# A language-model tower on one core: attention's set-up, routing batches, expert weights and the dispatch residual rearranged

**Profile.** How to read it: one execution, slowest core, us unless ns; L and a number is a source line. 1 busy time by engine, 2 the same in 40 slices (tenths; PEclk the granted TensorE clock), 3 DMA queues, 4 the chain that set the end, 5 groups by cost and what they waited for, 6 DMA issues and landing times. The chain is left out here.

```text
span 2930.6 us, 43465 instructions
## 1 busy us (share of the span) xinstructions
PE 2563.0 (87%) x14839; PEld 2024.5 (69%) x14839; DVE 2086.3 (71%) x3542; ACT 1177.1 (40%) x2316; POOL 1517.8 (52%) x1629
## 2 busy tenths in 40 slices
PE   0799888988819999995599999999999589999999
PEld 0566666666619999995365555555555279999999
DVE  6576666666626665563599999999986567777775
ACT  0565555555404333331233333333332145555554
POOL 0555666666551222221567666766754135555556
PEclk9898888888859999997799999999999589999999
DMA  9000000000023222211223232323322854444441
GB/s 245 5 4 13 27 26 19 14 14 13 10 61 94 75 79 86 87 51 53 72 97 105 96 105 101 107 92 104 105 90 80 251 175 138 137 130 140 134 131 58
DMA packets 169005, 250.57 MB, mean 85 GB/s; under 512 B 33812, under 2 KB 83506, under 8 KB 168282
## 3 DMA queue, kind: packets, MB, share of 16 engines
q1 hardware_dynamic: 142904, 201.88, 21.0%
q0 software_dynamic: 15488, 35.49, 4.2%
q10 hardware_dynamic: 10402, 10.49, 1.1%
HBM read 141.04 MB, written 115.34 MB: 87 GB/s over the span
## 5 line engine op out<-in xcount | busy, mean ns | idle before, releaser
L1260 PE MATMUL disp_a<-disp_w,disp_xn 128*128 128x512 f32 x1024 | 461.6, 593 | 3.9 <-DVE slots_acc L1422 2.2
L1729 POOL TENSOR_TENSOR comb_c_lo<-comb_cc,comb_c_hi 128x512 fp32r<-128x512 f32 x256 | 330.2, 1293 | 252.2 <-ACT comb_c_hi L1706 240.0
L1297 ACT ACTIVATE disp_w<-disp_w 128x1024 f32<-128x1024 f32 x128 | 135.6, 1060 | 535.6 <-DVE disp_w L1399 535.6
L1260 PEld LDWEIGHTS disp_a<-disp_w,disp_xn 128*128 128x128 f32 x1024 | 193.4, 189 | 202.4 <-issue 181.7
L1682 PE MATMUL comb_y<-all_hi,comb_c_hi 128*128 128x256 f32 x1024 | 297.9, 291 | 4.2 <-POOL comb_c_lo L1729 4.2
L1682 PE MATMUL comb_y<-all_hi,comb_c_lo 128*128 128x256 f32 x1024 | 290.4, 284 | 0.0
L1682 PE MATMUL comb_y<-all_lo,comb_c_hi 128*128 128x256 f32 x1024 | 290.3, 283 | 0.0
L1327 POOL TENSOR_TENSOR disp_halves<-disp_w 128x512 f32<-128x512 f32 x128 | 165.4, 1292 | 197.4 <-ACT disp_w L1297 196.9
L1718 ACT ACTIVATE comb_e<-comb_l 128x512 f32<-128x512 f32 x256 | 153.0, 598 | 264.6 <-PE comb_l L1666 264.1
L132 PE MATMUL disp_l<-all_hi,disp_xT_hi 128*128 128x512 f32 x512 | 238.3, 465 | 16.1 <-ACT disp_lb L1299 15.9
L1332 POOL TENSOR_TENSOR disp_w<-disp_w,disp_ru 128x1024 f32<-128x1024 f32 x128 | 248.5, 1942 | 5.4 <-DVE disp_ru L1410 5.4
(11 more groups left out here) (261 smaller groups left out, 7237.0 us busy)
## 6 DMA issues: line engine op xcount, KB each, us to landing
scratch_logits<-disp_lb SPq DMA_DIRECT2D x128, 512.0 KB, 2.7
comb_lt<-scratch_logits SPq DMA_DIRECT2D x64, 1024.0 KB, 5.1
moe_raw<-L_attn_W SPq DMA_DIRECT2D x16, 1024.0 KB, 6.9
sexp_ew<-L_ffn_expert_w SPq DMA_DIRECT2D x64, 256.0 KB, 3.7
scratch_dispatched<-att_zero ACTq DMA_DIRECT2D x10, 1024.0 KB
moe_xrow<-scratch_dispatched SPq DMA_DIRECT2D x40, 256.0 KB, 4.4
scratch_expert_rows<-moe_y POOLq DMA_DIRECT2D x40, 256.0 KB, 3.0
out<-all_res SPq DMA_DIRECT2D x16, 512.0 KB, 7.0
```

The costliest lines, as they stand in the source:

```text
L1260: mm = pe.matmul(p_a[bank % 3][:], xn[:, g % 2, 2 * m + a, h * (P + 1):h * (P + 1) + P], w[:, k % RING, a * QS:(a + 1) * QS], start=m == 0 ...
L1297: act.activation(w[:, k % RING], w[:, k % RING], ACT.Exp).then_inc(S["e"], 1)
L1729: pool.tensor_tensor(c_lo[:, k % WEIGHTS, :], cc[:, k % WEIGHTS, :], c_hi[:, k % WEIGHTS, :].bitcast(F32), ALU.subtract).then_inc(S["clo"], 1)
```

**Timings so far.**

- median of 3 executions: 2928.43 us (2927.92 to 2931.36)
- profiled execution: time, span of the trace: 2932.36 us, 2930.6 us
- busy share of the span: TensorE, VectorE, GpSimd, ScalarE: 87%, 71%, 52%, 40%
- busy in 86:800 us (attention's steps, 714 us): TensorE, VectorE, GpSimd: 632.59, 475.13, 449.55 us
- busy in 0:40 us: TensorE, VectorE, DMA share: 0.00, 28.05 us, 0.96
- busy in 811:840 us: TensorE, VectorE, GpSimd: 2.02, 6.81, 22.22 us
- busy in 868:1400 us (experts, 532 us): TensorE, VectorE: 478.13, 304.15 us

**Task.**

```python
# embedding: table row + mean of a 3-token window of 20 features, projected, fused, layernorm
fused = concat([emb[ids], window_mean(pca[ids]) @ proj_w + proj_b]) @ fus_w + fus_b
h = layernorm(fused) * ln_g + ln_b
# block: linear attention with rope, 16 heads, chunks of 64 tokens, gated; then top-2 of 8 experts
x = rmsnorm-attention(layernorm(h)) + layernorm(h)
for eid in range(8):                       # first 1280 (token, choice) pairs per expert
    hid = gelu(xf[tok] @ W1[eid] + b1[eid]) @ W2[eid] + b2[eid]
    out = out.at[tok].add(gate[:, None] * hid)
h = h + x + out
# soft mixture: 64 experts x 32 slots
logits = x @ phi_w.T + phi_b               # (8192, 2048)
D, C = softmax(logits, over slots), softmax(logits, over experts)
h = h + C @ (tanh(layernorm(D.T @ x)) @ expert_w + expert_b)
```

**Patch.** Five things are changed.

- Set-up of attention: the window lengths are worked out on 64x128 tiles, stored to DRAM and loaded back broadcast to 128x2048, in place of sums and a reciprocal on 128x2048; the one-hot rows are made in one operation; the embedding table is formed before the attention weights are there, with its two biases added by matmuls; ScalarE scales and rounds the weights, GpSimd makes their low parts. The zero fill of the scatter's target moves from ahead of the first step (ScalarE's queue) into steps 1 to 10 (SyncE's queue).
- Routing: the last 16 tiles go in four batches of 4, which pass their stages in two steps fewer; the rows buffer has three places.
- The first expert's weights are loaded at step 56 into the memory that held the attention weights, and VectorE splits them after its last step; the expert phase begins with them in place.
- Dispatch: the first of a token's two expert rows is scaled by ScalarE into the PSUM bank that the transposes use, VectorE adds the second and then the sum to the residual; the second row has two buffers, and a transpose waits until the next pair's residual has left the bank. Normalizing's later stages come one step later each.
- Dispatch: the buffer of half sums is single.

```diff
...
 ROUTE = 8
-ROUTED = [(8 * b, 8) for b in range(7)] + [(56, 4), (60, 4)]
+ROUTED = [(8 * b, 8) for b in range(6)] + [(4 * b, 4) for b in range(12, 16)]
...
+        def step_of(b, stage):
+            t, n = ROUTED[b]
+            return t + n + ((5, 6, 7, 8, 9, 10, 11, 11) if n == ROUTE else (5, 6, 6, 7, 8, 8, 9, 9))[stage]
...
+            ld(pcaT[:], io["pca"].rearrange("v f -> f v"), tab_in, True)
+            ld(pjw[:], io["proj_w"], tab_in)
+            ld(fus, io["fus_w"].rearrange("(k p) n -> p k n", p=P), tab_in)
+            ld(fus_row[:], io["fus_b"].rearrange("(a n) -> a n", a=1), tab_in)
+            sp.wait_ge(su_dve, FILLED)
+            ld(emb[0:VOCAB, :], io["emb"], tab_in)
+            ld(projT[:, :, VOCAB], io["proj_b"].rearrange("(k p) -> p k", p=P), tab_in, True)
+            sp.wait_ge(su_dve, COUNTED)
+            sp.wait_ge(lens, N_NEAR)
+            sp.dma_start(len_dram, inv[:]).then_inc(lens, 16)
             ld(sc1[:], io["norm1"].rearrange("(k p) -> p k", p=P), strided=True)
             ld(sc2[:], io["norm2"].rearrange("(k p) -> p k", p=P), strided=True)
+            sp.wait_ge(lens, N_NEAR + 16)
+            for b in range(BATCH):
+                ld(length[32 * b:32 * b + 32, :], len_dram[TPB * b:TPB * b + TPB, :].rearrange("(a t) p -> a (t p)", a=1).broadcast_to([32, SEQ]), lens)
...
             for n, w in enumerate(("Wq", "Wk", "Wv", "Wg")):
                 ld(raw[:, :, n * D:(n + 1) * D], io[w].rearrange("(k p) n -> p k n", p=P))
...
+            ld(raw_o, io["Wo"].rearrange("(k p) n -> p k n", p=P))
             for n, w in enumerate(("bq", "bk", "bv", "bg", "bo")):
                 for r in (0, 32):
                     ld(bias[r:r + 1, n * D:(n + 1) * D], io[w].rearrange("(a n) -> a n", a=1))
...
             for k, rows_of in enumerate((one, win)):
                 sp.wait_ge(feat_made, k + 1)
                 for b in range(BATCH):
                     ld(feat_dram[32 * k:32 * k + 32, b * SEQ:(b + 1) * SEQ], rows_of[32 * b:32 * b + 32, :], stored)
...
+            for b in range(BATCH):
+                ld(rope[:, b * TPB:(b + 1) * TPB, :], io["rope"].rearrange("(t p) c -> p t c", p=P))
             sp.wait_ge(stored, 16 * 2 * BATCH)
...
+                if 1 <= i <= N_SLOT // P // ZT:
+                    k = i - 1
+                    sp.dma_start(xd_dram[k * P * ZT:(k + 1) * P * ZT, :].rearrange("(a p) d -> p a d", a=ZT),
+                                 zero[:].rearrange("p (a d) -> p a d", a=1).broadcast_to([P, ZT, D])).then_inc(tab_in, 16)
...
+                if i == NT - 8:
+                    sp.wait_ge(w_low, 2 * DH + DH)
+                    sp.dma_start(next_raw[:, 0:DH * HID].rearrange("p (k n) -> p k n", k=DH),
+                                 io["W1"][0:1].rearrange("a (k p) n -> p (a k) n", p=P)).then_inc(loaded, 16)
+                    sp.dma_start(next_raw[:, DH * HID:2 * DH * HID].rearrange("p (m n) -> p m n", n=D),
+                                 io["W2"][0:1].rearrange("a (m p) n -> p (a m) n", p=P)).then_inc(loaded, 16)
...
+                if a == 2:
+                    pe.wait_ge(su_dve, BIASED)
+                    pe.wait_ge(w_low, 2 * DH + DH)
...
+            act.dma_start(pad_i[:, 1:P + 1], io["mask"].rearrange("b (t p) -> (b t) p", p=P)).then_inc(lens, 16)
...
             act.wait_ge(loaded, N_LOADED)
-            for k in range(N_SLOT // P // ZT):
-                act.dma_start(xd_dram[k * P * ZT:(k + 1) * P * ZT, :].rearrange("(a p) d -> p a d", a=ZT),
-                              zero[:].rearrange("p (a d) -> p a d", a=1).broadcast_to([P, ZT, D])).then_inc(filled, 16)
-            act.dma_start(yd_dram[N_SLOT:N_SLOT + 1, :], zero[0:1, :]).then_inc(filled, 16)
+            for k in range(DH):
+                act.activation(raw[:, k, :], raw[:, k, :], ACT.Copy, scale=sc1[:, k:k + 1]).then_inc(w_high, 1)
+            act.copy(wo_hi, raw_o)
+            for k in range(DH):
+                act.wait_ge(w_high, k + 1)
+                act.copy(w_hi[:, k, :], raw[:, k, :]).then_inc(w_high, 1)
...
-            pool.wait_ge(summed, 1)
-            pool.tensor_tensor(win, win, length, ALU.mult).then_inc(averaged, 1)
+            for k in range(DH):
+                pool.wait_ge(w_high, DH + k + 1)
+                pool.tensor_tensor(w_lo[:, k, :], raw[:, k, :], w_hi[:, k, :].bitcast(F32), ALU.subtract).then_inc(w_low, 2)
+            pool.tensor_tensor(wo_lo, raw_o, wo_hi.bitcast(F32), ALU.subtract).then_inc(w_low, DH)
             pool.wait_ge(su_dve, READY)
-            pool.wait_ge(filled, 16 * (N_SLOT // P // 8 + 1))
...
+                    if t0 + v == 0:
+                        pool.wait_ge(tab_in, N_TAB + 16 * (N_SLOT // P // ZT + 1))
                     t = t0 + v
+                    if n < ROUTE:
+                        pool.wait_ge(S["xr"], min(t + SC + 1, NT))
                     for k in range(TOP):
-                        pool.indirect_dma_start(xd_dram, bass.IndirectOffsetOnAxis(ap=srow[:, bt % 2, k, v:v + 1], axis=0),
+                        pool.indirect_dma_start(xd_dram, bass.IndirectOffsetOnAxis(ap=srow[:, bt % 3, k, v:v + 1], axis=0),
                                                 xr[:, t % XR, :], None, bounds_check=N_SLOT - 1,
                                                 oob_is_err=False).then_inc(scattered[t % SC], 16)
...
+            dve.wait_ge(lens, N_NEAR)
+            st.link(dve.tensor_copy(near[:], pad_i[:]))
+            st.link(dve.tensor_tensor(inv[:], near[:, 0:P], near[:, 1:P + 1], ALU.add))
+            st.link(dve.tensor_tensor(inv[:], inv[:], near[:, 2:P + 2], ALU.add))
+            st.link(dve.tensor_scalar(inv[:], inv[:], 1.0, None, ALU.max))
+            st.link(dve.reciprocal(inv[:], inv[:]))
+            dve.engine_nop().then_inc(su_dve, 1)
...
+            dve.tensor_scalar(one, ids, row, isb, ALU.is_equal, ALU.max).then_inc(feat_made, 1)
...
             st.link(dve.tensor_tensor(opad[:, 1:SEQ + 1], one, mpad[:, 1:SEQ + 1], ALU.mult))
-            dve.tensor_scalar(one, one, isb, None, ALU.max).then_inc(feat_made, 1)
-            st.did(dve.tensor_tensor(length, mpad[:, 0:SEQ], mpad[:, 1:SEQ + 1], ALU.add))
-            st.link(dve.tensor_tensor(win, opad[:, 0:SEQ], opad[:, 1:SEQ + 1], ALU.add))
-            st.did(dve.tensor_tensor(length, length, mpad[:, 2:SEQ + 2], ALU.add))
-            st.link(dve.tensor_tensor(win, win, opad[:, 2:SEQ + 2], ALU.add))
-            st.link(dve.tensor_scalar(length, length, 1.0, None, ALU.max))
-            dve.reciprocal(length, length).then_inc(summed, 1)
...
-            for k in range(DH):
-                split_weights(st, raw[:, k, :], raw[:, k, :], w_hi[:, k, :], w_lo[:, k, :], sc1[:, k:k + 1])
...
+            st.link(dve.tensor_tensor(win, opad[:, 0:SEQ], opad[:, 1:SEQ + 1], ALU.add))
+            st.link(dve.tensor_tensor(win, win, opad[:, 2:SEQ + 2], ALU.add))
+            dve.wait_ge(lens, N_NEAR + 16 * (1 + BATCH))
+            dve.tensor_tensor(win, win, length, ALU.mult).then_inc(feat_made, 1)
...
+            dve.wait_ge(loaded, N_LOADED)
+            st.link(dve.memset(bias_hl.bitcast(F32), 0.0))
+            st.did(dve.tensor_copy(bias_hl[0:1, :], bias[0:1, :]))
+            st.did(dve.tensor_copy(ones_b[:], ones_f[:]))
...
+            dve.wait_ge(loaded, N_LOADED + 32)
+            for piece in range(2 * DH):
+                c = slice(piece * HID, (piece + 1) * HID)
+                split_weights(st, next_raw[:, c], next_raw[:, c], next_hi[:, c], next_lo[:, c], sc2[:, piece:piece + 1] if piece < DH else None)
+            st.sync()
...
-            weights(0)
+            sp.sem_inc(S["w_raw"], 32)
...
-            for piece in range(4):
-                low(0, 0, piece)
+            pool.sem_inc(S["w_part"], 4)
...
-            for piece in range(4):
-                high(0, 0, piece)
+            dve.sem_inc(S["w_hi"], 4)
...
-        yb = sb("yb", [P, 2, TOP, D])
+        yb0, yb1 = sb("yb0", [P, 2, D]), sb("yb1", [P, 2, 2, D])
...
-        halves = sb("halves", [P, 2, PE_N, SOFT_P // 2])
+        halves = sb("halves", [P, PE_N, SOFT_P // 2])
...
-        FETCH, RESIDUAL, RSTD, NORMAL, TURN, HIGH, LOW = 0, 2, 3, 4, 6, 6, 7
+        FETCH, SCALE, RESIDUAL, RSTD, NORMAL, TURN, HIGH, LOW = 0, 2, 3, 4, 5, 7, 7, 8
...
                 wait(pe, S["xTlo"], n)
+                if n >= MP and m < MP - 1:
+                    pe.wait_ge(S["h2"], 2 * (n + 2))
...
+            def scale(n):
+                act.wait_ge(S["gat"], 64 * (n + 1))
+                wait(act, S["xTlo"], n - 1 if n >= MP and n % MP > 0 else n)
+                for a in range(2):
+                    t = 2 * n + a
+                    act.activation(p_t[:, a * D:(a + 1) * D], yb0[:, a, :], ACT.Copy, scale=gates[:, 0, t:t + 1]).then_inc(S["scaled"], 1)
...
             for n in range(MP):
+                scale(n)
                 normal(n)
                 high(n)
             for k in range(NS):
...
             def fetch(n, a):
```

(156 more changed lines are left out.)

59 lines of the change are left out of this document (23 added, 36 removed).

**Effect.** The kernel now needs 1.8% less time.

The changed kernel takes 2878.43 us (median of 4, 2876.77 to 2882.05), the kernel before 2929.89 us in the same comparison (2927.92 to 2934.59): a ratio of 0.9823, 95% interval 0.9808 to 0.9839.

What follows compares the result with a forecast made beforehand. The phases follow one another, so shortening idle stretches between them comes off the end, with no difference in dispatch's steps. 16 + 8 + 7 - 5 = 26 us off 2928.4 gave 2902 us, range 2886 to 2920.

Steps and rivals of the forecast that it cites:

- The step that failed: Dispatch's steps: TensorE busy 714.70 and VectorE 697.32 of 733 us, four residual operations kept, so no difference expected.
- The strongest way to end slower: Dispatch's steps: new waits around the one PSUM bank stall TensorE, 42 us, time 2944 us; chance of slower 0.06.
- Set-up: Ahead of attention's tile 0: GpSimd starts on it at about 60 us instead of 76.6, 16 us off.
- Attention's end: Behind attention's last tile: 12 scatters move earlier, 15 us; 7 us given back in steps 61 to 66; 8 us off.
- Expert start: Behind the last scatter: weights are split during the scatters, only the first rows are waited for, 7 us off.
- Dispatch's first pairs: Start of dispatch: the second buffer brings nothing and a scaling by ScalarE joins the chain, 5 us on.

**Why the prediction was wrong.**

It forecast 2902 us as 16 + 8 + 7 - 5 = 26 us off. It was 51 us. The step that failed is that in dispatch's steps (from the first logits matmul to the last accumulating one) nothing would change, since VectorE keeps four residual operations, those that add a pair's expert rows to the residual. The steps gave 20.4 us, most of what was missed; the other terms, each of them mis-sized, the experts' phase (0.3 us) and the stretch behind the steps (-2.0 us) make up the rest.

**The main cause that was missed: the residual operations had two inputs in SBUF and were stopped while GpSimd worked; with one input moved to PSUM they are not.** The count of operations was taken for their cost. In the steps they took 1088 ns in the mean, against 450 ns ahead of the steps. Of 112, the 49 that began while a tensor operation of GpSimd ran took 1.90 us in the mean and 3.75 us at most, and each ended 0.28 or 0.29 us behind the end of such an operation; the other 63 took at most 0.49 us. VectorE so delayed ScalarE's copy of the logits, and TensorE waited for it 15.9 us in all.

With the sum in PSUM the residual operations take 417 to 442 ns, TensorE's wait for that copy is 2.9 us, and the steps went from 839.7 to 819.3 us. Of these 20.4 us, TensorE's recorded idle time (20.3 us before, 6.7 us after, by stretches of 841 and 820 us) shows 13.6. The starts of its matmuls show them all: 24.5 us less between an accumulating matmul and the logits matmul behind it, where that wait lies, and 4.1 us more elsewhere.

Moving only that sum from PSUM back to SBUF, all waits and stages kept, gave 2903.5 us instead of 2878.4 us, and steps of 847.3 us, with the residual operations at 1176 to 1262 ns. There TensorE waited longer for the residual, ahead of its transposes (10.4 us), than for ScalarE's copy (6.3 us), so slow residual operations cost the time in both kernels, but in part by another wait. The whole old dispatch phase gave 2892.6 us. With the half sums in two buffers again, but the sum in PSUM, it was 2876.1 us, no slower. So the place of one operand is the cause, and the later stages and the single buffer do not give the gain by themselves. That it is GpSimd's work that stops the operations is read from when they begin and end; no run took that work away.

The Trainium skill, "SBUF — State Buffer", section "Who interferes with whom", says that a VectorE instruction with two SBUF inputs contends with a GpSimd instruction that reads SBUF, and that one with at most one SBUF input, outside certain fast modes, does not. This case's traces agree: 1088 ns with two, 417 to 442 ns with one. The same section of the Trainium skill says that `tensor_scalar` can enter those fast modes and contend. The SBUF-to-SBUF one of 2 columns that follows the residual went from 170 ns, when none of the 28 began during a tensor operation of GpSimd, to 1082 ns, when all 28 did.

**What would have shown it.** The profile before had a row for the residual operations in the steps, 1088 ns in the mean, beside 1.80 us for four in the first pairs. The totals of a stretch of the steps, TensorE busy 714.70 of 733 us, stood in the prediction beside the expectation of no difference, and the 18 us of slack only as room for losing time. That slack was time to be won.

**The strongest way to end slower**, waits of TensorE around the one PSUM bank that the sum and the transposes share, did not come: after the change no wait of TensorE for that bank shows in the steps. It does come when the residual is slow: with the sum in SBUF, 20 waits of 10.4 us in all.

**Set-up: 16 us forecast, 19.8 us measured.** The mechanism was right by the trace, though no run undid this part: the features come first (first token matmul at 45.6 us; forecast about 50), and GpSimd's low parts bound tile 0 (56.8 us; forecast 60).

**Attention's end: 8 us forecast, 2.5 us measured from trace to trace.** The scatters behind the last tile became shorter by 13.5 us (15 forecast; 30 began behind GpSimd's last addition before and 18 after) and 11.0 us were lost ahead of them (7 forecast). With the old routing batches and their stages put back alone, the stretch between the first and the last addition was 693.6 us instead of 701.7 us and the last scatter came at 831.3 us instead of 824.6 us. So the batches by themselves give 6.7 us, near the forecast. The other 4 us of loss are small parts (1.7 us before the first addition, 1.2 us over the steps, 1.3 us behind the last), which no run took apart; the zero fills during steps 1 to 10 were not tested.

**Expert start: 7 us forecast, 12.9 us measured.** The term was mis-sized, and this part too is read from the traces alone. Two operations of GpSimd, to 872.1 us, were read as the end of the weight split, but the stretch of the timeline that was read ends at 872 us. A longer stretch has three of them, to 874.3 us, and 28.3 us pass between the last scatter and the first expert matmul, not 24:

```profile
852.21 0.36 SPq L923 DMA_DIRECT2D moe_ident<-consts  x1
...
858.27 1.38 SPq L932 DMA_DIRECT2D moe_xrow<-scratch_dispatched  x2
...
866.58 7.76 POOL L1025 TENSOR_TENSOR moe_w_lo<-moe_raw,moe_w_hi 128x1024 fp32r<-128x1024 f32 x3 [0.63 <-DVE moe_w_hi L1061]
```

After the change they are 15.4 us. The split runs during the scatters (811.8 to 820.9 us), and SyncE, with no weight loads ahead, issues the first rows 2.0 us into the phase instead of 6.1 us:

```profile
830.34 0.35 SPq L964 DMA_DIRECT2D moe_ident<-consts  x1
...
832.36 0.94 SPq L973 DMA_DIRECT2D moe_xrow<-scratch_dispatched  x2
```

**Dispatch's first pairs: 5 us on forecast, 3.7 us measured.** The second buffer brings nothing there, as foreseen: the next gathers still start behind the reciprocal root. ScalarE's scaling takes 0.87 us of a pair's 12.3 us.

**What to carry to other kernels.**

Compare an operation's mean duration in the busy stretch with its duration where the other engines rest; where the two differ by a factor, something holds the operation up, and it is worth looking at what the other engines run at its start and at its end. Which operand lies where can be worth more than one operation less. An engine that is busy 97% of a stretch has 3% to give, and the wait that takes them is to be named before the term is called zero. Before the end of a piece of work is taken from a timeline, the stretch is to go on until the next piece has begun.

**What the runs showed of the hardware.**

- A stopped residual operation ends 0.28 or 0.29 us behind the end of a tensor operation of GpSimd. For 43 of the 49 in the steps of the kernel before, that was the one that ran when they began; 6 ended behind a later one only. One of these 6 began at 1673.10 us, while GpSimd's operation of 1672.94 to 1674.22 us ran, and ended at 1676.37 us, behind the next one too (1674.18 to 1676.08 us). The longest took 3.75 us before and 4.02 us with the sum in SBUF, more than GpSimd's longest tensor operation there of about 2 us. With the sum in SBUF, 19 operations that are recorded as beginning 0.19 to 0.56 us ahead of GpSimd's half sums were held up too, until GpSimd's operation behind these had ended. That GpSimd's operations, issued back to back, go ahead of a waiting VectorE operation is how these rows read; no run separated them.
- The stop moves on to the next operation that can be stopped: with the sum in PSUM, the operation of 2 columns takes it, 30.3 us in all, and here it costs TensorE nothing that shows. With the half sums in two buffers 22 of these 28 began during a tensor operation of GpSimd and took 1.00 us in the mean; the other 6 took 0.17 us.
- The short routing batches, with GpSimd's scatters put four in a step, cost attention's steps 8.1 us and saved 14.8 us behind them (39.4 to 24.6 us).
